# Relation attention with a residual layer norm: the mask is added by GpSimd instead of TensorE, and ScalarE takes over the row statistics

## The chip, the cores and the metric

The kernel runs on one core of a Trainium2 chip. The metric is the device time of one execution in microseconds. The kernel before took 755.88 us, the median of 3 runs (755.17 to 757.77). One more execution was profiled; its durations are those read below.

## The reference

For each of 16 graphs there are 1024 nodes with 256 features, `x[16, 1024, 256]`, and an adjacency matrix `adj[16, 1024, 1024]` of zeros and ones that is symmetric and has a full diagonal. Cut to what matters:

```
e_struct[i, j, r] = sum_d x[i, d] * x[j, d] * a_rel[r, d]
e_time[i, j, r]   = sum_t cos(adj[i, j] * time_w[t]) * t_rel[r, t]
e     = leaky_relu(e_struct + e_time, 0.2)
alpha = softmax_j( adj in 1..5 ? e[..., adj - 1] : -9e15 )
out   = layernorm(x + alpha @ x)        # over the 256 features, eps 1e-5
```

With this `adj` only relation 1 occurs, and the scores of one graph form a symmetric matrix. The kernel uses both facts; it checks them by a few bounds and has a general path for everything else, which doesn't run with these inputs.

## The kernel before, in words

A batch (one graph) is 8 tiles of 128 rows. Everything is one software pipeline over q, the index of a row tile, from 0 to 127. Each engine has a `step(q)` that issues its share of several stages at different distances: scores for row tile q+12, transposes of x for q+14, the mask conversion for q+4, the attention product for q-1 and so on. The first and the last 16 steps are written out; between them a hardware loop runs six times over 16 steps (two batches). Order on every engine is program order; engines meet through semaphores.

Scores (`multiply_scores`, L793). TensorE computes only the blocks on and below the diagonal, 36 of 64, with three fp32r products each for accuracy. ScalarE writes a steep copy to SBUF (`steep_scores`, L457), and VectorE combines it with the PSUM value into the leaky score and keeps the maximum (`leaky_scores`, L594). The blocks stay in `leaky`, in which two batches share the space of one triangle each.

Mask. SyncE loads a row tile of `adj`, and GpSimd turns it into `bits` in bf16, zero or minus 2 to the 80th (`convert`, L382). A DMA transpose gives `maskT` (L319). For row tile q with c = q mod 8, two halves of the transposed scores are put together in `probs`:

- blocks c to 7 are read straight from `leaky` by symmetry; VectorE adds `maskT` to them (`mask_scores`, L567);
- blocks 0 to c-1 lie in `leaky` the other way round. TensorE transposes each into the PSUM tile `ps_sT` (L789), and a second product, `bits` against a bf16 identity, adds its mask in PSUM (L790). These are 28 blocks per batch, 448 in all.

ScalarE takes the exponential of both halves (L446, L448), with the batch's negated maximum as bias. It rounds the result to `pT_hi` (L429), VectorE subtracts to get `pT_lo` (L572), and TensorE multiplies by x in 24 products with a column of ones beside x (`attend`, L824).

Rows. VectorE inverts the sum (L610), scales and adds x (`add_x`, L614), and computes mean and variance with `bn_stats` (L619) and `bn_aggr` (L623). Once per batch, spread over steps 3 and 4 in seven places per step, 12 small operations of 128x8 give the reciprocal root by Newton steps (`normaliser`, L515 to L524), and L640 gives the shift. GpSimd applies them to each tile (`apply_norm`, L396) in steps 5 to 7, three, three and two. GpSimd also splits x into `x_hi` and `x_lo` (`split_x`, L388 and L390). The last batch is normalised in two parts, shared by GpSimd and ScalarE.

GpSimd's order in a step is convert, split_x, apply_norm. Its `convert(q+4)` waits until the buffer of `bits` is free, by `sT_ready` of row tile q. On VectorE a step is: invert, add_x, bn_stats, on odd steps the lower part of x transposed (`lower_xT`, L578 and L581), bn_aggr, leaky_scores, lower_pT, mask_scores for q+2, with the normaliser's places between them.

Of the kernel before, what the change touches and what calls it, by code (L numbers as in the profile page):

```python
# [15 lines left out]
P = 128  # L16
# [64 lines left out]
def relation_attention(nc: bass.Bass, x: bass.AP, adj: bass.AP, a_rel: bass.AP, t_rel: bass.AP, time_w: bass.AP,  # L81
# [15 lines left out]
    with ExitStack() as ctx:  # L97
# [10 lines left out]
        ident_bits = sb("ident_bits", [P, P], BF16)  # L108
# [29 lines left out]
        stats = sb("stats", [P, PAIR, 6])  # L138
        moments = sb("moments", [P, 2, TILES, 2])
        rstd = sb("rstd", [P, 2, TILES])  # L140
# [52 lines left out]
        ident_bits_ready = sem("ident_bits_ready")  # L193
# [33 lines left out]
        stats_ready = sem("stats_ready")  # L227
# [141 lines left out]
        def _(pool):  # L369
# [4 lines left out]
            pool.wait_ge(ident_ready, 1)  # L374
            pool.tensor_scalar(ident_bits[:], ident[:], 1.0, 1.0, ALU.mult, ALU.mult).then_inc(ident_bits_ready, 1)

            def convert(j, loop):

                until_all(pool, loop, (adj_loaded[j % ADJ_SLOTS], 16 * (j // ADJ_SLOTS + 1), 16 * PAIR // ADJ_SLOTS),
                          (mask_turned[(j - BITS_SLOTS) % MASK_SLOTS], 16 * ((j - BITS_SLOTS) // MASK_SLOTS + 1), 16 * PAIR // MASK_SLOTS),  # L380
                          (sT_ready, (j - BITS_SLOTS) // TILES * (TILES - 1) + (j - BITS_SLOTS) % TILES, 2 * (TILES - 1)))
                pool.tensor_scalar(bits[:, j % BITS_SLOTS, :], adj_rows[:, j % ADJ_SLOTS, :], -1.0, MASKED, ALU.add, ALU.mult).then_inc(bits_ready, 1)  # L382

# [15 lines left out]
            def step(q, loop):  # L399
                if present(q + CONVERTED, loop):  # L400
# [17 lines left out]
        def _(act):  # L418
# [31 lines left out]

            def steep_scores(s, loop):
# [15 lines left out]
            def step(q, loop):  # L467
# [9 lines left out]
                if present(q + 1, loop):  # L477
                    exponentials(q + 1, loop)
                if q % 2 == 0 and present(q + PREP, loop):
                    raise_xT(q + PREP, loop)  # L480
# [23 lines left out]
            step(ALL + 1, None)  # L504
            apply_last(0)
# [6 lines left out]
        def _(dve):  # L512
            def newton_rsqrt(k, result, value, tmp):
                if k == 0:
                    return dve.tensor_scalar(value, value, EPS, None, ALU.add)  # L515
# [96 lines left out]
            def add_x(q, loop):  # L612
                until_all(dve, loop, (out_stored[q // TILES % 2], 32 * (q // PAIR), 32), (inv_ready, q + 1, PAIR))
                dve.scalar_tensor_tensor(out=y[:, q // TILES % 2, q % TILES, :], in0=ps_o[:, q % 2, 0:D], scalar=inv[:, q % PAIR:q % PAIR + 1],  # L614
                                         in1=x_rows[:, q % PAIR, :], op0=ALU.mult, op1=ALU.add).then_inc(y_ready, 1)

            def row_stats(q, loop):
                until(dve, y_ready, q + 1, loop, PAIR)
                dve.bn_stats(stats[:, q % PAIR, :], y[:, q // TILES % 2, q % TILES, :]).then_inc(stats_ready, 1)  # L619

            def row_moments(q, loop):
                until_all(dve, loop, (stats_ready, q + 1, PAIR))
                dve.bn_aggr(moments[:, q // TILES % 2, q % TILES, :], stats[:, q % PAIR, :]).then_inc(moments_ready, 1)  # L623

            def normaliser(q, place, loop):
# [11 lines left out]
                if k < NEWTON_OPS:  # L637
                    newton_rsqrt(k, rstd[:, half, :], var, newton[:]).then_inc(norm_step, 1)
                else:
                    dve.scalar_tensor_tensor(out=shift[:, half, :], in0=mean, scalar=-1.0, in1=rstd[:, half, :],  # L640
                                             op0=ALU.mult, op1=ALU.mult).then_inc(norm_ready, 1)

            def normaliser_of_last(part):
# [7 lines left out]
                dve.scalar_tensor_tensor(out=shift[:, 1, first:last], in0=mean, scalar=-1.0, in1=result,  # L651
                                         op0=ALU.mult, op1=ALU.mult).then_inc(norm_ready, 1)
# [16 lines left out]
            def step(q, loop):  # L669
# [5 lines left out]
                if present(q - 3, loop):  # L675
                    row_stats(q - 3, loop)
# [11 lines left out]
                if present(q - 3, loop):  # L688
                    row_moments(q - 3, loop)
# [21 lines left out]
            def general():  # L711
                with dve.Fori(0, B) as b:
                    with dve.Fori(0, TILES) as t:
# [33 lines left out]
                        dve.bn_stats(stats[:, 0, :], g_y).then_inc(g_stats_ready, 1)  # L747
                        dve.wait_ge(ident_ready, 1)
                        dve.wait_ge(g_stats_ready, g + 1)
                        dve.bn_aggr(moments[:, 0, 0, :], stats[:, 0, :]).then_inc(g_moments_ready, 1)  # L750
                        dve.wait_ge(g_moments_ready, g + 1)
                        for k in range(NEWTON_OPS):
                            newton_rsqrt(k, rstd[:, 0, 0:1], moments[:, 0, 0, 1:2], newton[:, 0:1]).then_inc(g_rstd_step, 1)
# [23 lines left out]
        def _(pe):  # L777
            pe.wait_ge(ident_ready, 1)
            pe.wait_ge(ident_bits_ready, 1)

            def transpose_scores(q, loop):
# [3 lines left out]
                until(pe, group_stored, (q // TILES + 1) * GROUPS, loop, 2 * GROUPS)  # L785
                until(pe, probs_ready, q, loop, PAIR)
                until(pe, bits_ready, q + 1, loop, PAIR)
                for a in range(c):
                    pe.matmul(ps_sT[:, a, :], block_at(half, c, a), ident[:], is_transpose=True, start=True, stop=False)  # L789
                    last = pe.matmul(ps_sT[:, a, :], bits[:, q % BITS_SLOTS, a * P:(a + 1) * P], ident_bits[:], start=False, stop=True)  # L790
# [115 lines left out]
```

## Time and profile before

| | |
|---|---|
| median of 3 runs | 755.88 us |
| profiled execution | 754.28 us, of which the span is 752.4 |
| granted TensorE clock, mean | 0.984 of full |
| VectorE: L572, 128 times | 168.3 us |
| VectorE: L619 and L623, 128 times each | 53.4 and 22.5 us |
| GpSimd: L382, L390, L396, L388 | 140.1, 130.7, 103.7, 70.7 us |
| TensorE: L789 and L790, 448 times each | 89.1 and 83.0 us |

Busy time is the time in which at least one instruction of an engine is under way. Matmuls overlap, so the sum of their durations is more than TensorE's time: what one costs is read from the distance between two starts (the pitch), not from its duration. The same holds to a smaller degree for the short instructions of VectorE. An instruction's duration also holds any time in which it was issued but could not yet work.

### The profile page before, as it was taken

How to read it: one execution, taken by the hardware profiler on the slowest of the kernel's cores; microseconds unless marked ns; L12 is line 12 of the kernel's file. 1: busy time of each engine (PE TensorE's matmuls, PEld its weight loads, DVE VectorE, ACT ScalarE, POOL GpSimd, SP SyncE). 2: the span in 40 equal slices, each digit the busy share in tenths (PEclk: the TensorE clock that was granted, in tenths of full speed). 3: DMA queues.
4: the chain of work that ended last, by engine and by line, in shares of the span. 5: the costliest groups of instructions: out<-in, count | busy, mean ns of one | idle time of the engine just before them, and what ended most of it. 6: DMA issues, size and time to landing. Idle time of an engine off the chain costs nothing.

```text
span 752.4 us, 18322 instructions
## 1 busy us (share of the span) xinstructions
PE 703.6 (94%) x5396; PEld 670.8 (89%) x5396; DVE 655.1 (87%) x1717; ACT 468.5 (62%) x761; POOL 441.5 (59%) x514
## 2 busy tenths in 40 slices
PE   3789999999999999899998999989998999999793
PEld 3679999999989999899998999989998999999793
DVE  2588999999979999799997999889997999999785
ACT  3577666767566676566665676666665567566461
POOL 1445558476654846558583674836657385666940
PEclk9999999999999999999999999999999999999998
DMA  2795748669584765748566495755848457474612
GB/s 70 230 257 153 205 147 230 203 152 257 161 214 143 208 203 153 225 161 227 183 189 180 161 244 171 228 148 155 251 146 256 142 178 230 145 234 138 179 45 79
DMA packets 149755, 136.98 MB, mean 182 GB/s; under 512 B 84160, under 2 KB 133312, under 8 KB 149696
## 3 DMA queue, kind: packets, MB, share of 16 engines
q1 hardware_dynamic: 147968, 136.35, 61.9%
q14 instruction: 42, 0.34, 0.2%
q8 instruction: 17, 0.28, 0.2%
q10 hardware_dynamic: 1728, 0.01, 0.1%
HBM read 100.67 MB, written 16.78 MB: 156 GB/s over the span
## 4 chain that ended last, share of the span: by engine, by line
PE 42%; DVE 33%; issue 16%; POOL 3%; DVEq 2%; ACT 2%; DMA 1%; POOLq 0%; ACTq 0%; SPq 0%
PE ps_o L824 22%; PE ps_scores L804 14%; DVE pT_lo L572 9%; DVE probs L567 6%; DVE ax_lo L581 4%; DVE stats L619 3%; PE ps_sT L789 3%; DVE leaky L594 3%; DVE y L614 2%; PE ps_x L814 2%; PE ps_sT L790 1%; DVE newton L521 1%; POOL y L396 1%; DVEq L284 1%; DVE xT_lo L578 1%
## 5 line engine op out<-in xcount | busy, mean ns | idle before, releaser
L824 PE MATMUL ps_o<-x_hi,pT_hi 128*128 128x258 f32 x1024 | 301.0, 294 | 4.1 <-POOL x_lo L390 4.1
L824 PE MATMUL ps_o<-x_hi,pT_lo 128*128 128x258 f32 x1024 | 291.7, 285 | 0.0
L824 PE MATMUL ps_o<-x_lo,pT_hi 128*128 128x258 f32 x1024 | 290.9, 284 | 0.0
L382 POOL TENSOR_SCALAR bits<-adj_rows 128x1024 bf16<-128x1024 int32 x128 | 140.1, 1095 | 215.8 <-PE ps_sT L790 182.3
L457 ACT ACTIVATE leaky<-ps_scores,steep_c 128x256 f32<-128x256 f32 (+2 forms) x192 | 111.5, 581 | 243.1 <-PE ps_scores L804 243.0
L824 PEld LDWEIGHTS ps_o<-x_hi,pT_hi 128*128 128x128 f32 x1024 | 196.2, 192 | 5.9 <-POOL x_lo L390 4.3
L824 PEld LDWEIGHTS ps_o<-x_lo,pT_hi 128*128 128x128 f32 x1024 | 196.5, 192 | 0.6
L824 PEld LDWEIGHTS ps_o<-x_hi,pT_lo 128*128 128x128 f32 x1024 | 195.4, 191 | 0.0
L572 DVE TENSOR_TENSOR pT_lo<-probs,pT_hi 128x1024 fp32r<-128x1024 f32 x128 | 168.3, 1315 | 2.2 <-ACT pT_hi L429 1.7
L804 PE MATMUL ps_scores<-xT_hi,ax_hi 128*128 128x384 f32 (+2 forms) x384 | 136.3, 355 | 21.6 <-DVE maxes L594 18.0
L429 ACT ACTIVATE pT_hi<-probs 128x1024 fp32r<-128x1024 f32 x128 | 134.6, 1051 | 19.9 <-PE ps_o L824 19.9
L390 POOL TENSOR_TENSOR x_lo<-x_rows,x_hi 128x256 fp32r<-128x256 f32 x128 | 130.7, 1021 | 10.7
L804 PE MATMUL ps_scores<-xT_hi,ax_lo 128*128 128x384 f32 (+2 forms) x384 | 133.4, 348 | 0.0
L804 PE MATMUL ps_scores<-xT_lo,ax_hi 128*128 128x384 f32 (+2 forms) x384 | 133.2, 347 | 0.0
L567 DVE TENSOR_TENSOR probs<-leaky,maskT 128x1024 f32<-128x1024 f32 (+7 forms) x128 | 107.8, 842 | 18.8 <-DMA maskT<-bits 3.0
L396 POOL TENSOR_SCALAR y<-y,rstd,shift 128x256 f32<-128x256 f32 x123 | 103.7, 851 | 33.1 <-DVE shift L640 19.2
L804 PEld LDWEIGHTS ps_scores<-xT_hi,ax_hi 128*128 128x128 f32 x384 | 73.7, 192 | 29.9 <-DVE maxes L594 16.7
L448 ACT ACTIVATE probs<-probs,neg_max 128x1024 f32<-128x1024 f32 (+7 forms) x128 | 98.9, 773 | 0.0
L388 POOL TENSOR_SCALAR x_hi<-x_rows 128x256 fp32r<-128x256 f32 x128 | 70.7, 552 | 45.7 <-PE ps_o L824 26.7
L789 PE MATMUL ps_sT<-ident,leaky 128*128 128x128 f32 x448 | 89.1, 279 | 0.0
L790 PE MATMUL ps_sT<-ident_bits,bits 128*128 128x128 bf16 x448 | 83.0, 221 | 0.0
L804 PEld LDWEIGHTS ps_scores<-xT_hi,ax_lo 128*128 128x128 f32 x384 | 73.7, 192 | 5.3
(69 smaller groups left out, 902.1 us busy)
## 6 DMA issues: line engine op xcount, KB each, us to landing
adj_rows<-in_adj_dram SPq DMA_DIRECT2D x128, 512.0 KB, 3.8
x_prep<-in_x_dram SPq DMA_DIRECT2D x64, 256.0 KB, 2.9
x_rows<-in_x_dram SPq DMA_DIRECT2D x64, 256.0 KB, 2.9
out_dram<-y SPq DMA_DIRECT2D x30, 512.0 KB, 3.9
maskT<-bits SPq DMA_TRANSPOSE x128, 2.8
out_dram<-y SPq DMA_DIRECT2D x1, 768.0 KB, 3.7
out_dram<-y SPq DMA_DIRECT2D x1, 256.0 KB, 3.6
a_cols<-in_L_gnn_a_rel_dram ACTq DMA_DIRECT2D x2, 2.5 KB, 3.5
```

What stands on the lines that cost most here:

```text
L382: pool.tensor_scalar(bits[:, j % BITS_SLOTS, :], adj_rows[:, j % ADJ_SLOTS, :], -1.0, MASKED, ALU.add, ALU.mult).then_inc(bits_ready, 1)
L390: pool.tensor_tensor(x_lo[:, half, c, 0:D], x_rows[:, g % PAIR, :], x_hi[:, half, c, 0:D].bitcast(F32), ALU.subtract).then_inc(x_lo_ready, 1)
L396: pool.tensor_scalar(y[:, half, c, :], y[:, half, c, :], rstd[:, half, c:c + 1], shift[:, half, c:c + 1], ALU.mult, ALU.add).then_inc(appl ...
L429: act.activation(pT_hi[:, q % 2, :, :], probs[:, q % 2, :, :], ACT.Copy).then_inc(pT_hi_ready, 1)
L448: act.activation(probs[:, q % 2, c:TILES, :], probs[:, q % 2, c:TILES, :], ACT.Exp, bias=neg_max[:, half:half + 1], scale=1.0).then_inc(pr ...
L457: act.activation(blocks_of_row(half, row, column, count), ps_scores[:, n % 2, 0:count * P].rearrange("p (c i) -> p c i", i=P), ACT.Relu, b ...
L567: dve.tensor_tensor(probs[:, q % 2, c:TILES, :], blocks_of_column(half, c), maskT[:, q % MASK_SLOTS, c:TILES, :], ALU.add).then_inc(masked ...
L572: dve.tensor_tensor(pT_lo[:, q % 2, :, :], probs[:, q % 2, :, :], pT_hi[:, q % 2, :, :].bitcast(F32), ALU.subtract).then_inc(pT_lo_ready, 1)
L789: pe.matmul(ps_sT[:, a, :], block_at(half, c, a), ident[:], is_transpose=True, start=True, stop=False)
L790: last = pe.matmul(ps_sT[:, a, :], bits[:, q % BITS_SLOTS, a * P:(a + 1) * P], ident_bits[:], start=False, stop=True)
L804: last = pe.matmul(target, left[:, row, d, :], right[:, half, d, columns], start=(d == 0 and m == 0), stop=(d == DC - 1 and m == 2))
L824: last = pe.matmul(ps_o[:, q % 2, 0:DS], left[:, q % 2, a, :], right[:, half, a, :], start=(a == 0 and m == 0), stop=(a == TILES - 1 and m ...
```

## The change

Two things are changed.

The mask of the blocks below the diagonal is now added before the transpose and not behind it. GpSimd gets `mask_row(q)`: it adds `bits` of row tile q to the c blocks of that row in `leaky`, in place, in one `tensor_tensor` with two SBUF inputs (c = 1 to 7; 128 to 896 elements per partition). It stands first in GpSimd's step, two row tiles ahead. It waits for all scores of the batch, for `bits` and for `masked_ready` of the row tile before, since mask_scores reads the same blocks unmasked. TensorE's transposes wait for the new semaphore `row_masked`, the bf16 products go, and `bits` is released by `row_masked` instead of `sT_ready`.

The row statistics are made another way. `add_x` gets an accumulator that sums the row. VectorE makes minus the mean from it (`row_mean`, one element per partition), and ScalarE computes the square of y minus mean with an accumulator (`row_squares(q-3)`, behind the exponentials and ahead of `raise_xT`). The first Newton operation divides by 256 as it adds epsilon. `bn_stats` and `bn_aggr` are gone from this path. Also gone is the bf16 identity with its setup.

```
 def mask_row(q, loop):                                   # GpSimd, new
     c, half = q % TILES, q // TILES % 2
     if c == 0:
         return
     until_all(pool, loop, (group_stored, (q // TILES + 1) * GROUPS, 2 * GROUPS),
               (masked_ready, q, PAIR), (bits_ready, q + 1, PAIR))
     row = blocks_of_row(half, c, 0, c)
     pool.tensor_tensor(row, row, bits[:, q % BITS_SLOTS, 0:c * P].rearrange("p (a j) -> p a j", j=P),
                        ALU.add).then_inc(row_masked, 1)

 def step(q, loop):                                       # GpSimd
+    if present(q + 2, loop):
+        mask_row(q + 2, loop)
     if present(q + CONVERTED, loop):
         convert(q + CONVERTED, loop)
...
 def row_squares(q, loop):                                # ScalarE, new
     half, c = q // TILES % 2, q % TILES
     until_all(act, loop, (mean_ready, q + 1, PAIR), (moments_ready, q, PAIR))
     act.activation(squares[:], y[:, half, c, :], ACT.Square, bias=moments[:, half, c, 0:1],
                    accum_out=moments[:, half, c, 1:2]).then_inc(moments_ready, 1)
...
 # ScalarE's step, behind exponentials(q + 1)
+    if present(q - 3, loop):
+        row_squares(q - 3, loop)
...
 # VectorE
-    in1=x_rows[:, q % PAIR, :], op0=ALU.mult, op1=ALU.add).then_inc(y_ready, 1)
+    in1=x_rows[:, q % PAIR, :], op0=ALU.mult, op1=ALU.add,
+    accum_out=row_sums[:, q % PAIR:q % PAIR + 1]).then_inc(y_ready, 1)
-def row_stats(q, loop):
-    until(dve, y_ready, q + 1, loop, PAIR)
-    dve.bn_stats(stats[:, q % PAIR, :], y[:, q // TILES % 2, q % TILES, :]).then_inc(stats_ready, 1)
-def row_moments(q, loop):
-    until_all(dve, loop, (stats_ready, q + 1, PAIR))
-    dve.bn_aggr(moments[:, q // TILES % 2, q % TILES, :], stats[:, q % PAIR, :]).then_inc(moments_ready, 1)
+def row_mean(q, loop):
+    until_all(dve, loop, (y_ready, q + 1, PAIR))
+    dve.tensor_scalar(moments[:, q // TILES % 2, q % TILES, 0:1], row_sums[:, q % PAIR:q % PAIR + 1],
+                      -1.0 / D, None, ALU.mult).then_inc(mean_ready, 1)
...
 # VectorE's step: row_stats(q - 3) goes; row_mean(q - 2) stands where row_moments(q - 3) stood
...
 # TensorE
 def transpose_scores(q, loop):
-    until(pe, group_stored, (q // TILES + 1) * GROUPS, loop, 2 * GROUPS)
+    until(pe, row_masked, q // TILES * (TILES - 1) + c, loop, 2 * (TILES - 1))
     until(pe, probs_ready, q, loop, PAIR)
-    until(pe, bits_ready, q + 1, loop, PAIR)
     for a in range(c):
-        pe.matmul(ps_sT[:, a, :], block_at(half, c, a), ident[:], is_transpose=True, start=True, stop=False)
-        last = pe.matmul(ps_sT[:, a, :], bits[:, q % BITS_SLOTS, a * P:(a + 1) * P], ident_bits[:], start=False, stop=True)
+        last = pe.transpose(ps_sT[:, a, :], block_at(half, c, a), ident[:])
     last.then_inc(sT_ready, 1)
```

## Rows read from the trace of the kernel before

**Rows 1.** The page, part 1: busy time, share of the span, instructions of each engine.

```profile
PE 703.6 (94%) x5396; PEld 670.8 (89%) x5396; DVE 655.1 (87%) x1717; ACT 468.5 (62%) x761; POOL 441.5 (59%) x514
```

**Rows 2.** Busy time by stretch: an ordinary batch, then one with a turn.

```profile
core 0: us, PE busy (x) PEld busy (x) DVE busy (x) ACT busy (x) POOL busy (x), PEclk, DMA share, GB/s
410.86:454.05 43.19, 43.19 (x340) 41.51 (x339) 40.26 (x107) 29.06 (x48) 28.99 (x32) 1.00 0.69 199
454.05:499.99 45.94, 43.92 (x341) 41.84 (x340) 40.44 (x106) 28.82 (x48) 28.07 (x32) 1.00 0.61 186
```

**Rows 3.** Waits: engine, tile and line, awaited; us in total, times, longest.

```profile
POOL bits L382 <- PE ps_sT L790: 182.3, 87, 6.2
```

**Rows 4.** Timeline of VectorE and GpSimd: start, us, engine, line, instruction.

```profile
388.65 1.04 POOL L382 TENSOR_SCALAR bits<-adj_rows 128x1024 bf16<-128x1024 int32 x1 [0.54 <-PE ps_sT L790]
388.98 1.79 DVE L572 TENSOR_TENSOR pT_lo<-probs,pT_hi 128x1024 fp32r<-128x1024 f32 x1
389.66 1.37 POOL L388 TENSOR_SCALAR x_hi<-x_rows 128x256 fp32r<-128x256 f32 x1
390.90 1.23 DVE L567 TENSOR_TENSOR probs<-leaky,maskT 128x1024 f32<-128x1024 f32 x1
...
415.24 1.08 POOL L390 TENSOR_TENSOR x_lo<-x_rows,x_hi 128x256 fp32r<-128x256 f32 x1
415.94 0.41 DVE L515 TENSOR_SCALAR moments<-moments 128x8 f32<-128x8 f32 x1
```

**Rows 5.** Lines L382, L388, L390, L396 of GpSimd: ns min/median/max, first and last start.

```profile
L382 POOL TENSOR_SCALAR bits<-adj_rows x128: 1035/1043/1841, 25.1 to 716.6; 128x1024 bf16<-128x1024 int32 x128
L388 POOL TENSOR_SCALAR x_hi<-x_rows x128: 397/404/1487, 13.9 to 709.5; 128x256 fp32r<-128x256 f32 x128
L390 POOL TENSOR_TENSOR x_lo<-x_rows,x_hi x128: 634/742/1737, 14.4 to 710.0; 128x256 fp32r<-128x256 f32 x128
L396 POOL TENSOR_SCALAR y<-y,rstd,shift x123: 547/557/1636, 113.5 to 747.2; 128x256 f32<-128x256 f32 x123
```

**Rows 6.** VectorE's L572 and L567 likewise, and L521's group (busy us, mean ns).

```profile
L572 DVE TENSOR_TENSOR pT_lo<-probs,pT_hi x128: 1187/1222/1906, 48.5 to 736.2; 128x1024 fp32r<-128x1024 f32 x128
L567 DVE TENSOR_TENSOR probs<-leaky,maskT x128: 293/826/1549, 42.3 to 730.4; 128x1024 f32<-128x1024 f32 x16, 128x896 f32<-128x896 f32 x16, 128x768 f32<-128x768 f32 x16, 128x640 f32<-128x640 f32 x16
L521 DVE TENSOR_TENSOR newton<-rstd 128x8 f32<-128x8 f32 x45 | 18.4, 410 | 0.1
```

**Rows 7.** Timeline of TensorE: transposes with mask, transposes of x alone.

```profile
387.27 0.28 PE L789 MATMUL ps_sT<-ident,leaky 128*128 128x128 f32 x1
387.44 0.28 PE L789 MATMUL ps_sT<-ident,leaky 128*128 128x128 f32 x1
...
388.30 0.61 PE L814 MATMUL ps_x<-ident,x_prep 128*128 128x128 f32 x4
```

**Rows 8.** Groups of instructions by line: VectorE's statistics and accumulator read.

```profile
L619 DVE BATCH_NORM_STATS2 stats<-y 128x6 f32<-128x256 f32 x128 | 53.4, 417 | 0.0
L623 DVE BATCH_NORM_AGGREGATE moments<-stats 128x2 f32<-128x6 f32 x128 | 22.5, 176 | 4.7 <-issue 1.7
L594 DVE DVE_READ_ACCUMULATOR2_ANT maxes<- 128x1 f32 x192 | 15.8, 83 | 0.0
```

**Rows 9.** Timeline of VectorE: L619 and the next start.

```profile
406.17 0.42 DVE L619 BATCH_NORM_STATS2 stats<-y 128x6 f32<-128x256 f32 x1
406.50 0.67 DVE L578 TENSOR_TENSOR xT_lo<-ps_x,xT_hi 128x512 fp32r<-128x512 f32 x1
```

**Rows 10.** ScalarE's L464 (ns min/median/max), and a table load's group.

```profile
L464 ACT ACTIVATE y<-y,shift,rstd x5: 584/585/600, 741.8 to 747.1; 128x256 f32<-128x256 f32 x5
L448 ACT ACT_TABLE_LOAD x1 | 1.3, 1283 | 0.0
```

**Rows 11.** Busy time by stretch (columns as in rows 2): step 5, then step 1.

```profile
381.70:387.00 5.30, 5.30 (x47) 5.23 (x46) 4.99 (x16) 2.74 (x5) 4.67 (x6) 1.00 0.71 192
405.40:410.80 5.40, 5.40 (x36) 5.29 (x35) 5.13 (x14) 2.90 (x5) 2.05 (x3) 0.83 0.54 161
```

More of the change, by code:

```diff
@@ L399, in step @@
             def step(q, loop):
+                if present(q + 2, loop):
+                    mask_row(q + 2, loop)
                 if present(q + CONVERTED, loop):
@@ L478, in step @@
                     exponentials(q + 1, loop)
+                if present(q - 3, loop):
+                    row_squares(q - 3, loop)
                 if q % 2 == 0 and present(q + PREP, loop):
@@ L504, in _ @@
             step(ALL + 1, None)
+            step(ALL + 2, None)
             apply_last(0)
@@ L614, in add_x, with row_mean @@
                 dve.scalar_tensor_tensor(out=y[:, q // TILES % 2, q % TILES, :], in0=ps_o[:, q % 2, 0:D], scalar=inv[:, q % PAIR:q % PAIR + 1],
[L615 to L623, printed above, removed]
+                                         in1=x_rows[:, q % PAIR, :], op0=ALU.mult, op1=ALU.add,
+                                         accum_out=row_sums[:, q % PAIR:q % PAIR + 1]).then_inc(y_ready, 1)
+            def row_mean(q, loop):
+                until_all(dve, loop, (y_ready, q + 1, PAIR))
+                dve.tensor_scalar(moments[:, q // TILES % 2, q % TILES, 0:1], row_sums[:, q % PAIR:q % PAIR + 1], -1.0 / D, None,
+                                  ALU.mult).then_inc(mean_ready, 1)
             def normaliser(q, place, loop):
@@ L650, in normaliser_of_last @@
                     dve.wait_ge(norm_step, (B - 1 + part) * NEWTON_OPS + (k + 1))
-                dve.scalar_tensor_tensor(out=shift[:, 1, first:last], in0=mean, scalar=-1.0, in1=result,
-                                         op0=ALU.mult, op1=ALU.mult).then_inc(norm_ready, 1)
+                dve.tensor_tensor(shift[:, 1, first:last], mean, result, ALU.mult).then_inc(norm_ready, 1)
             def check_batch(n, loop):
@@ L687, in step @@
                 normaliser(q, 3, loop)
-                if present(q - 3, loop):
-                    row_moments(q - 3, loop)
+                if present(q - 2, loop):
+                    row_mean(q - 2, loop)
                 normaliser(q, 4, loop)
@@ L784, in transpose_scores @@
                     return
-                until(pe, group_stored, (q // TILES + 1) * GROUPS, loop, 2 * GROUPS)
+                until(pe, row_masked, q // TILES * (TILES - 1) + c, loop, 2 * (TILES - 1))
                 until(pe, probs_ready, q, loop, PAIR)
-                until(pe, bits_ready, q + 1, loop, PAIR)
                 for a in range(c):
-                    pe.matmul(ps_sT[:, a, :], block_at(half, c, a), ident[:], is_transpose=True, start=True, stop=False)
-                    last = pe.matmul(ps_sT[:, a, :], bits[:, q % BITS_SLOTS, a * P:(a + 1) * P], ident_bits[:], start=False, stop=True)
+                    last = pe.transpose(ps_sT[:, a, :], block_at(half, c, a), ident[:])
                 last.then_inc(sT_ready, 1)
```

35 lines of the change are left out of this document (18 added, 17 removed).

## The prediction

> **What bounds the kernel now.** I read the page's head first: TensorE is busy 94% of the span, VectorE 87%, ScalarE 62%, GpSimd 59% [rows 1]. Two engines are near full, so the next view is the one by stretches. An ordinary batch of eight steps (from one reciprocal L610 to the eighth after it) takes 43.19 us and TensorE is busy for all of it; VectorE is busy 40.26 us, and the rest of its time is the short gaps between its instructions. The batch after it holds a turn of the hardware loop and takes 45.94 us [rows 2]. So TensorE and VectorE walk in step, neither with anything to give. GpSimd is busy 29 us of the 43 and is the only engine that seems to have room: over the whole span its mask conversion L382 waits 182.3 us for the transposes that release its buffer [rows 3]. ScalarE has room too.
>
> The question is whether GpSimd's room is real. The timeline of both engines says that it is partly not. GpSimd's convert L382 runs 388.65 to 389.69. VectorE's subtraction L572, with two SBUF inputs, is put at 388.98 with 1.79 us and ends at 390.77, 1.08 us after the convert's end; GpSimd's L388 starts at 389.66, takes 1.37 us and ends at 391.03, just after L572 [rows 4]. Undisturbed they take 1.22 and 0.40 [rows 5, 6]. Each waits until the other's whole instruction is over. A 128x8 `tensor_scalar` of VectorE does so too: L515 at 415.94 takes 0.41 and ends when GpSimd's L390 ends, at 416.32 [rows 4]. This is one resource, used in turns: I call it the shared port.
>
> The Trainium skill (SBUF — State Buffer, section "SBUF: two separate sides") gives the rule: the pair of ports is an exclusive lock, held for a whole instruction, between a GpSimd instruction and a VectorE instruction with two SBUF inputs or in a two-port mode. The rows above agree. By it GpSimd's wait for TensorE is not free time for whatever is put there.
>
> **The change, part by part.** Profiled execution: 754.28 us, 752.4 of it span; the median is 755.88. I work out changes and add them to the median, 1.6 above the profiled one. Fourteen batches run under full load; the last two, which multiply no new scores, and the ramp count little.
>
> *TensorE loses 28 bf16 products per batch.* A transpose with its mask product has a pitch of 0.17 us (387.27 to 387.44); four plain transposes of x take 0.61 together, and the last 0.27 or 0.28 of that is the length of one, so their pitch is 0.11 [rows 7]. Saving 0.06 x 28 = 1.7 us per batch: TensorE needs 41.5 instead of 43.2.
>
> *VectorE loses the statistics.* L619 takes 0.417 us, but the next instruction starts 0.33 after it (406.17 to 406.50) [rows 8, 9]; 8 x 0.33 = 2.6 us per batch. L623 (0.176) goes and `row_mean`, one element per partition, comes in its place at the same kind of price: nothing. `add_x` now has an accumulator, whose read takes 0.083 as the one of L594 does [rows 8]: 8 x 0.08 = 0.65 back. Net -2.0 us per batch. Bounds: -2.6 (the read hides in the wait for y) and -1.3 (`row_mean` must wait for add_x and its read, which follow directly on even steps).
>
> *ScalarE gains 8 squares per batch*, 128x256 from SBUF with a pointer bias. The nearest row, L464, takes 0.585 [rows 10]; bounds 0.4 and 0.8 (with a read of the accumulator). About 5 us per batch on an engine that is busy 29 of 43 [rows 2]: hidden. The squares stand behind the exponentials and ahead of raise_xT, which the next odd step's lower_xT reads; more than a microsecond lies between. At the very end the chain of the last tile grows by the mean, a hop and the square, less the L619 saved: +0.5 us, twice at most.
>
> *GpSimd gains `mask_row`, seven per batch*, of 128 to 896 elements. Not in the trace; nearest rows: two inputs, 256 elements, L390 0.634 at its shortest; one input, L388 0.397 for 256 and L382 1.035 for 1024 [rows 5]. The one-input pair gives 0.83 ns per element and 0.19 fixed; with that fixed part L390 gives 1.73 ns per element. So a row of c blocks takes 0.19 + 0.22c: 0.41 to 1.74, and the seven 7 x 0.19 + 28 x 0.222 = 7.5 us per batch. Bounds: 4.3 if it ran at the one-input rate; 9.1 if at the pace of L390's median of 0.742. I take 7.5, since L390 is the same kind of operation and its shortest is the one that nothing disturbed. The ident_bits setup goes, hidden by the loads.
>
> The Trainium skill (GPSIMD Engine Reference, section "Elementwise — side-by-side cycle accounting") has some 2.6 cycles per element for a two-input op at 1.2 GHz. By that estimate the 3584 elements cost 7.8 us and with the fixed parts 9.1; the trace's L390 is faster than the page, and the sum below goes by the trace.
>
> *The port.* Per batch GpSimd holds it 8 x (1.04 + 0.40 + 0.63 + 0.55) = 21.0 us [rows 5], VectorE 8 x 1.08 for L572 and, for L567, eight sizes between 0.29 and 1.23 less the same 0.14 of tail, 4.9 [rows 4, 6]; Newton's small ones about 1. Together 35.5 of 43.2. With mask_row 43.0 of 43.2. The port needs all of the present batch, before anyone waits in it badly. This undoes both savings: TensorE could go to 41.5 and VectorE to 41.2, the port can not.
>
> *What waiting costs.* Steps are numbered by q modulo 8. Where GpSimd is nearly full now, from step 5 on (busy 4.67 of 5.30), VectorE loses 0.57 on L572 of the next step [rows 4, 11]; with, by estimate, half of that in its neighbours I put the loss in such a step at 0.35 us. In step 1 GpSimd is busy 2.05 of 5.40 and nothing is lost [rows 11]. After the change steps 0 to 2 are as full as 5 to 7: +0.35 x 3 = 1.1. Steps 3 and 4 hold the Newton chain: L521 already takes 0.410 on average where so small an instruction (L623) takes 0.176 [rows 6, 8]. There `mask_row` (c = 5 and 6, 1.3 and 1.5 us) starts with the step, just ahead of the chain's operation at place 0, which stands in front of add_x: +1.0; the rest of the chain meets a GpSimd 1.4 times as loaded, +0.6; L572 and L567 there +0.6. Steps 5 to 7, where 1.74 us of mask_row pushes the applies against L572: +0.3. `row_mean`, if it needs the port: +0.2. Sum +3.8, net of -2.0: +1.8 us per batch, batch 45.0, in which the port is used to 95%. Bounds of the waits: +1.0 (GpSimd's pieces fall into VectorE's PSUM work, where add_x, leaky and lower_xT leave the port alone) and +6 (row_mean waits each time, and after each L572 a pending GpSimd instruction goes before L567).
>
> 14 x 1.8 = 25, tail +1: **782 us**.
>
> **Rivals.**
> *A, the port packs well.* VectorE's waits grow by 1.0 only and mask_row costs nearer 6: the batch is then 43.2 - 2.0 + 1.0 = 42.2, 14 us less: 742. For it: now GpSimd mostly waits for TensorE and falls in place by itself, and mask_row starts when L567 has just let the port go. Against: the port's sum of 43.0. This is the other side; it decides at waits of +2.0 per batch. By the Trainium skill's two-input price, 1.5 us more on the port per batch, this rival falls away.
> *B, gain and waits cancel*: 756.
> *C, GpSimd comes late.* It is one queue, and mask_row(q+2) stands in front, behind the applies of the step before. In step 5 it needs 1.74 + 2.07 + 1.65 = 5.5 us of port while VectorE leaves it 4.0 of 5.3; it is 1.5 behind, then some 2.4 by step 0. TensorE needs the row one step later. If the lag passes 2.6 us, TensorE waits for row_masked, ScalarE for TensorE: 1 us in two steps of eight, +2 per batch on top: 810. For it: the sum of [rows 5]. Against: steps 6 and 7 have hardly a row to mask.
> *D, Square needs its own table.* ScalarE's table load is 1.283 us [rows 10]; two per step would give some 41 us more per pair of batches on 58 + 10: 108 against 89, so some 900 us. Against: Relu, Copy and Exp already live together with no load inside the loop.
>
> **Numbers.** Forecast 0.50 (782); C 0.18 (810); D 0.02; B 0.08; A 0.22 (742). The likeliest case has its own range of 768 to 798. Both signs hold chance, so the range goes from A's 742 to 812. Faster by over 0.3% 0.22, within 0.3% (some 2.3 us, what a measurement tells from none) 0.08, slower 0.70.
>
> **What would show it.** Right: GpSimd busy over 85%, L390 and L388 with medians far over 0.74 and 0.40; L572, L567 and L521 longer; TensorE idle in ordinary batches, waiting for VectorE's leaky L594; L619's row gone with the batch yet over 44 us. A shows as an ordinary batch under 43 with L572 still near 1.3. C shows as TensorE's transposes waiting for mask_row. D as hundreds of table loads. The whole is wrong if mask_row runs well under 1.7 ns per element, or if GpSimd's waits on VectorE place its work so that L572 meets none.

## The result and the profile after

| | before | after |
|---|---|---|
| median | 755.52 us (754.01 to 757.77) | 790.66 us (788.53 to 792.57) |
| ratio | | 1.046, 95% interval 1.042 to 1.051 |
| span of the profiled execution | 752.4 us | 790.8 us |

The changed kernel is 35 us slower; 26 were forecast (782), with 768 to 798 as the likeliest case's range. First the page's line of busy times (busy us, share, instructions), to be held against [rows 1]:

```profile
PE 691.7 (87%) x4948; PEld 655.2 (83%) x4948; DVE 674.8 (85%) x1717; ACT 529.7 (67%) x1017; POOL 570.1 (72%) x625
```

Every engine but TensorE is busier in us, and none is near its span. TensorE, busy throughout an ordinary batch before, now idles. The stretches that answer to [rows 2], an ordinary batch and one with a turn of the loop (columns as there), show it:

```profile
428.76:474.51 45.75, 40.98 (x298) 39.12 (x297) 42.50 (x107) 31.93 (x62) 37.97 (x40) 0.96 0.65 174
474.51:523.21 48.70, 44.66 (x324) 42.20 (x324) 41.46 (x105) 33.16 (x65) 33.38 (x39) 1.00 0.65 184
```

TensorE is idle for 4.8 of 45.75 us. By the waits of this stretch 2.7 of them are waits for VectorE's leaky scores and 2.1 is one wait for GpSimd's `x_lo` (L400), at 469.93. Over the whole run that second wait was there once before and is there ten times after (engine, tile, line, awaited: us, times, longest):

```profile
PE ps_o L824 <- POOL x_lo L390: 4.1, 1, 4.1
PE ps_o L836 <- POOL x_lo L400: 19.7, 10, 2.3
```

In the loop it comes once in two batches. The granted clock of the stretch is 0.96, where it was 1.00; what this adds was not separated.

VectorE's busy time rose by 2.2 us (40.26 to 42.50) although an operation of 0.33 us per step was taken from it. So its remaining instructions became longer. The groups by line say which (busy us, mean ns of one | idle time before):

```profile
L538 DVE TENSOR_SCALAR rstd<-moments 128x8 int32<-128x8 int32 x15 | 15.6, 1038 | 0.0
L540 DVE TENSOR_SCALAR rstd<-rstd 128x8 int32<-128x8 int32 x15 | 14.6, 974 | 0.5
L542 DVE TENSOR_TENSOR newton<-rstd 128x8 f32<-128x8 f32 x45 | 7.1, 158 | 0.1
L545 DVE SCALAR_TENSOR_TENSOR rstd<-newton,rstd 128x8 f32<-128x8 f32 x45 | 24.1, 535 | 0.0
L623 DVE TENSOR_SCALAR spread_max<-ones,column_max 128x128 f32<-128x128 f32 x16 | 21.1, 1318 | 0.6
L679 DVE SCALAR_TENSOR_TENSOR good<-inv,good 128x8 f32<-128x8 f32 x16 | 12.0, 747 | 0.5
L593 DVE TENSOR_TENSOR pT_lo<-probs,pT_hi 128x1024 fp32r<-128x1024 f32 x128 | 185.6, 1450 | 3.6 <-ACT pT_hi L441 2.3
```

Eight numbers per partition take over a microsecond at L538. Three of the same operations before (now L538, L540 and L623):

```profile
L517 DVE TENSOR_SCALAR rstd<-moments 128x8 int32<-128x8 int32 x15 | 2.3, 153 | 0.0
L519 DVE TENSOR_SCALAR rstd<-rstd 128x8 int32<-128x8 int32 x15 | 2.6, 172 | 0.5
L602 DVE TENSOR_SCALAR spread_max<-ones,column_max 128x128 f32<-128x128 f32 x16 | 9.0, 561 | 0.6
```

Before, L545 took 266 and L679 took 223 ns; L542 fell, from the 410 of [rows 6] to 158. By the counts per batch that is 0.88 + 0.80 + 3 x 0.27 + 0.76 + 0.52 - 3 x 0.25 = 3.0 us. L593, which was L572, went from 168.3 to 185.6 us in all, 1.1 per batch. Less about 0.25 for mask_scores (107.8 to 103.8 us), VectorE's instructions grew by some 3.9 us per batch.

The timeline of GpSimd and VectorE (start, us, engine, line) shows what they wait for, in the middle of step 3 and in step 5:

```profile
433.61 1.40 POOL L391 TENSOR_TENSOR leaky<-leaky,bits 128x640 f32<-128x640 f32 x1
434.99 1.04 POOL L381 TENSOR_SCALAR bits<-adj_rows 128x1024 bf16<-128x1024 int32 x1
...
433.99 1.05 DVE L538 TENSOR_SCALAR rstd<-moments 128x8 int32<-128x8 int32 x1
435.07 0.98 DVE L540 TENSOR_SCALAR rstd<-rstd 128x8 int32<-128x8 int32 x1
...
447.78 1.91 POOL L391 TENSOR_TENSOR leaky<-leaky,bits 128x896 f32<-128x896 f32 x1 [2.97 <-DVE probs L588]
448.37 1.40 DVE L623 TENSOR_SCALAR spread_max<-ones,column_max 128x128 f32<-128x128 f32 x1
449.69 0.68 DVE L599 TENSOR_TENSOR xT_lo<-ps_x,xT_hi 128x512 fp32r<-128x512 f32 x1
```

L391 is mask_row. L538 starts 0.38 us behind it and ends at 435.04, 0.03 after it (435.01); L540 starts with the convert L381 and ends at 436.05, where the convert ends at 436.03. The spread of the maximum (448.37) ends at 449.77, mask_row of seven blocks at 449.69, and lower_xT can only start then. Each of the three short instructions costs VectorE what was left of a long one of GpSimd, 1.0 to 1.4 us.

**Where the 38 us of the two profiles lie.** Taken from one reciprocal of VectorE to the eighth after it, the ten batches of the loop from the fourth on are 2.0 us longer on average: ordinary ones +1.8, those with a turn +2.2. That is 20 us. The first reciprocal comes 1.6 later, the first three batches add 6.8 and the last two before the final one 10.1. The worst of all is the last of these, 38.62 before and 45.55 after. In its steps no scores are multiplied. GpSimd works without a pause from 727.5 to 752.5, and VectorE's mask and TensorE wait for what it makes. Here are the waits of after between 715 and 765 us (engine, tile, line, awaited: us, times, longest):

```profile
DVE probs L588 <- DMA maskT<-bits: 8.0, 2, 4.9
PEld ps_sT L802 <- POOL leaky L391: 4.9, 1, 4.9
PE ps_sT L802 <- POOL leaky L391: 4.7, 1, 4.7
```

and GpSimd's timeline in the step that took 8.96 us (3.56 before):

```profile
739.92 2.59 POOL L406 TENSOR_SCALAR y<-y,rstd,shift 128x256 f32<-128x256 f32 x3
742.47 0.42 POOL L391 TENSOR_TENSOR leaky<-leaky,bits 128x128 f32<-128x128 f32 x1
742.87 1.04 POOL L381 TENSOR_SCALAR bits<-adj_rows 128x1024 bf16<-128x1024 int32 x1
```

The shortest mask_row, 0.42 us of work, stands behind three applies. TensorE waits 4.7 us for it, with the attention product in its queue behind the transposes. Before, TensorE needed only `bits` and `x_lo` of GpSimd there; its one wait for `x_lo`, 4.1 us, lay at 711.5.

### The profile page after: what moved, and what is told of

Its sections match the earlier page's. It is cut to its first block, busy times and chain, and to the rows that moved or that the text cites. A ratio compares the mean times of both kernels' runs of the same rounds, so it can differ in the third digit from the quotient of the medians.

```text
span 790.8 us, 18164 instructions
## 1 busy us (share of the span) xinstructions
PE 691.7 (87%) x4948; PEld 655.2 (83%) x4948; DVE 674.8 (85%) x1717; ACT 529.7 (67%) x1017; POOL 570.1 (72%) x625
## 4 chain that ended last, share of the span: by engine, by line
DVE 43%; issue 21%; PE 21%; POOL 8%; ACT 3%; DVEq 2%; DMA 1%; POOLq 0%; ACTq 0%
DVE pT_lo L593 13%; PE ps_o L836 10%; PE ps_scores L816 8%; DVE probs L588 7%; DVE ax_lo L602 5%; DVE y L635 3%; DVE leaky L615 3%; DVE rstd L545 2%; POOL bits L381 2%; DVE xT_lo L599 2%; POOL y L406 2%; DVE rstd L538 2%; POOL leaky L391 2%; ACT pT_hi L441 1%; DVEq L285 1%
## 5 line engine op out<-in xcount | busy, mean ns | idle before, releaser
L836 PE MATMUL ps_o<-x_hi,pT_hi 128*128 128x258 f32 x1024 | 304.1, 297 | 25.3 <-POOL x_lo L400 19.7
L836 PE MATMUL ps_o<-x_hi,pT_lo 128*128 128x258 f32 x1024 | 295.1, 288 | 0.0
L391 POOL TENSOR_TENSOR leaky<-leaky,bits 128x128 f32<-128x128 f32 (+6 forms) x112 | 139.4, 1244 | 174.5 <-DVE probs L588 130.8
L836 PEld LDWEIGHTS ps_o<-x_lo,pT_hi 128*128 128x128 f32 x1024 | 199.8, 195 | 0.6
L836 PEld LDWEIGHTS ps_o<-x_hi,pT_lo 128*128 128x128 f32 x1024 | 198.8, 194 | 0.0
L593 DVE TENSOR_TENSOR pT_lo<-probs,pT_hi 128x1024 fp32r<-128x1024 f32 x128 | 185.6, 1450 | 3.6 <-ACT pT_hi L441 2.3
L381 POOL TENSOR_SCALAR bits<-adj_rows 128x1024 bf16<-128x1024 int32 x128 | 141.8, 1108 | 2.5 <-DMA adj_rows<-in_adj_dram 2.5
L400 POOL TENSOR_TENSOR x_lo<-x_rows,x_hi 128x256 fp32r<-128x256 f32 x128 | 119.5, 933 | 10.7
L588 DVE TENSOR_TENSOR probs<-leaky,maskT 128x1024 f32<-128x1024 f32 (+7 forms) x128 | 103.8, 811 | 23.8 <-DMA maskT<-bits 8.6
L816 PEld LDWEIGHTS ps_scores<-xT_hi,ax_hi 128*128 128x128 f32 x384 | 74.1, 193 | 59.9 <-DVE maxes L615 45.5
L398 POOL TENSOR_SCALAR x_hi<-x_rows 128x256 fp32r<-128x256 f32 x128 | 93.2, 728 | 20.6 <-DMA x_rows<-in_x_dram 20.6
L406 POOL TENSOR_SCALAR y<-y,rstd,shift 128x256 f32<-128x256 f32 x123 | 85.6, 704 | 7.1 <-DVE shift L669 7.1
L458 ACT ACTIVATE probs<-ps_sT,neg_max 128x128 f32<-128x128 f32 (+6 forms) x112 | 76.0, 679 | 7.1 <-PE ps_sT L802 4.1
```

Source lines behind the costliest of these rows:

```text
L391: pool.tensor_tensor(row, row, bits[:, q % BITS_SLOTS, 0:c * P].rearrange("p (a j) -> p a j", j=P), ALU.add).then_inc(row_masked, 1)
L398: pool.tensor_scalar(x_hi[:, half, c, 0:D], x_rows[:, g % PAIR, :], 1.0, 1.0, ALU.mult, ALU.mult).then_inc(x_hi_ready, 1)
L400: pool.tensor_tensor(x_lo[:, half, c, 0:D], x_rows[:, g % PAIR, :], x_hi[:, half, c, 0:D].bitcast(F32), ALU.subtract).then_inc(x_lo_ready, 1)
L406: pool.tensor_scalar(y[:, half, c, :], y[:, half, c, :], rstd[:, half, c:c + 1], shift[:, half, c:c + 1], ALU.mult, ALU.add).then_inc(appl ...
L588: dve.tensor_tensor(probs[:, q % 2, c:TILES, :], blocks_of_column(half, c), maskT[:, q % MASK_SLOTS, c:TILES, :], ALU.add).then_inc(masked ...
L593: dve.tensor_tensor(pT_lo[:, q % 2, :, :], probs[:, q % 2, :, :], pT_hi[:, q % 2, :, :].bitcast(F32), ALU.subtract).then_inc(pT_lo_ready, 1)
```

## Experiments

Times are medians; the ratio is to the kernel before, run beside it on the same chip, with its 95% interval. "Changed kernel" is the one of the change. The medians of the kernel before lie between 754.2 and 758.3 us in these rounds, so a difference between times of two rounds is uncertain by some us, and the ratios are the safer guide.

**Which half costs.** One kernel has the mask's part alone, with `bn_stats` and `bn_aggr` kept; the other has the statistics' part alone, with the bf16 products kept. Both are the diff ahead of the prediction, by halves.

> The kernel before with the mask change alone: mask_row on GpSimd, no bf16 products; bn_stats and bn_aggr stay on VectorE. Theory (shared port): VectorE keeps its 2.0 us of statistics per batch and gets all the waits of the changed kernel, so this is slower than the changed kernel, 805 to 820 us. Rival (the statistics on ScalarE cost the time, by later moments and xT): this keeps TensorE's saving and no cost, 745 to 756.

Measured 790.52 us, 1.047 (1.044 to 1.049), against a before of 754.17.

> The kernel before with the statistics change alone: add_x with accumulator, row_mean, ScalarE squares; the bf16 mask products stay. Theory: VectorE sheds 2 us per batch but TensorE is full at 43.2 us per ordinary batch, so little is gained, 742 to 754. Rival (the statistics change costs the time): 770 or more.

Measured 741.87 us, 0.983 (0.981 to 0.985). Its ordinary batch, columns as above:

```profile
404.77:446.81 42.04, 42.04 (x335) 40.58 (x334) 38.83 (x106) 32.23 (x63) 28.27 (x32) 1.00 0.71 206
```

Statistics on ScalarE save 12 us by themselves. Beside mask_row they save nothing in all: 790.52 with VectorE's statistics, 790.66 without. My sum (805 to 820) had the two as terms that add, and it missed by 15 us. In an ordinary batch of the mask-only kernel steps 3, 4 and 5 last 7.43, 6.75 and 5.98 us, in the changed kernel 7.68, 6.72 and 5.99: no shorter, with 0.33 us less to do in each. There several of VectorE's instructions go on only when a long one of GpSimd is over, so time saved ahead of them can turn into waiting. Over the loop the ordinary batches are 1.0 us shorter with the statistics moved (45.5 on average against 46.4), those with a turn 0.9 longer (48.6 against 47.7). The loss shows in step 1 of the batch above (6.70 against 5.62) and in the step behind it (6.23 against 4.90). TensorE's wait for `x_lo` lies just there, 2.12 us in the changed kernel and 1.64 with the mask alone. That is 0.5 us of it; the rest was not separated.

**What the mask costs in all.** mask_row and the waits for it are taken out of the changed kernel:

```
-                if present(q + 2, loop):
-                    mask_row(q + 2, loop)
...
-                until(pe, row_masked, q // TILES * (TILES - 1) + c, loop, 2 * (TILES - 1))
+                until(pe, group_stored, (q // TILES + 1) * GROUPS, loop, 2 * GROUPS)
```

> The changed kernel without mask_row and without its waits: the mask of the blocks below the diagonal is left out altogether. It shows what both savings are worth when nothing is put on GpSimd. Theory: VectorE at about 41 and TensorE at 41.5 us per ordinary batch, so 24 to 30 us under the kernel before, 725 to 735. Rival (TensorE's products were hidden or VectorE's statistics were): 750 or more.

Measured 715.97 us, 0.948 (0.945 to 0.951), under what was expected; an ordinary batch:

```profile
393.28:433.20 39.92, 39.92 (x304) 38.78 (x303) 37.39 (x106) 32.12 (x63) 27.02 (x29) 1.00 0.73 214
```

So mask_row costs 75 us (790.7 less 716.0), against the 26 that dropping the bf16 products gives (741.9 less 716.0). Both savings together are worth 3.27 us per ordinary batch. My two terms made it 41.5. The batch of 43.19, in which TensorE counted as busy all through, was no floor: with the same products it fell to 42.04 above.

**Does it matter whether GpSimd reads?** Two kernels differ in one line, the operation in mask_row. Both have it behind the convert, which carries its waits in the loop, and both leave the mask out. (A kernel with memsets into a tile of their own gave no time, as the tile did not fit into SBUF.)

```
-                pool.tensor_tensor(row, row, bits[...], ALU.add)
+                pool.tensor_scalar(row, row, 1.0, 1.0, ALU.mult, ALU.mult)     # first kernel
+                pool.memset(row, 0.0)                                          # second kernel
```

> The changed kernel; the row's addition of the mask is replaced by a one-input tensor_scalar by 1.0 on the same blocks, in place, some 0.3 to 0.9 us long, and stands behind convert, which carries its waits. It leaves out the mask of the blocks below the diagonal. It reads SBUF. Theory (shared port): about half of the mask row's port time remains, so a time between the kernel without any row operation (716) and the changed one (790): 735 to 765. It is the partner of the memset kernel. Rival (queue position and the waits for VectorE alone): same time as the memset kernel.

Measured 738.09 us, 0.978 (0.973 to 0.983).

> As the kernel with the one-input row operation, but the operation is a memset of the same blocks (0.2 to 0.85 us). It leaves out the mask and the scores of the blocks below the diagonal. It writes SBUF and reads nothing. The Trainium skill, SBUF — State Buffer, section 'SBUF: two separate sides', lets a two-input instruction of VectorE exclude only a GpSimd one that reads: by that rule this is much nearer to the kernel without a row operation, 718 to 735, while the partner is slower by 10 us or more. Rival (the queue and its waits): equal to the partner within 3 us.

Measured 737.29 us, 0.978 (0.974 to 0.982). The two are equal, and the lower time expected of the memset missed. Yet which instructions hold each other differs by the kind of partner. The timeline of the memset kernel:

```profile
430.19 1.54 DVE L595 TENSOR_TENSOR pT_lo<-probs,pT_hi 128x1024 fp32r<-128x1024 f32 x1
430.59 0.20 POOL L394 MEMSET leaky<- 128x128 f32 x1
430.76 1.23 POOL L400 TENSOR_SCALAR x_hi<-x_rows 128x256 fp32r<-128x256 f32 x1
```

and of its partner:

```profile
431.37 1.53 DVE L595 TENSOR_TENSOR pT_lo<-probs,pT_hi 128x1024 fp32r<-128x1024 f32 x1
431.80 1.26 POOL L394 TENSOR_SCALAR leaky<-leaky 128x128 f32<-128x128 f32 x1
```

Under VectorE's two-input subtraction the memset finishes in 0.20 us, and the operation that reads, on the same block, takes 1.26 and ends 0.16 after the subtraction. The Trainium skill (SBUF — State Buffer, section "SBUF: two separate sides") says this: a VectorE op with two SBUF inputs takes the ports only against a GpSimd op that reads SBUF, one in a two-port mode against any. The traces agree with both halves. VectorE's one-input spread of the maximum takes 1197 ns on average in the memset kernel and 467 in the other. In the memset kernel it stands behind the convert and then behind the memset too, and ends at 420.27, 0.08 after it:

```profile
418.36 1.04 POOL L383 TENSOR_SCALAR bits<-adj_rows 128x1024 bf16<-128x1024 int32 x1 [3.20 <-DVE probs L590]
...
419.00 1.27 DVE L625 TENSOR_SCALAR spread_max<-ones,column_max 128x128 f32<-128x128 f32 x1
...
419.35 0.84 POOL L394 MEMSET leaky<- 128x896 f32 x1
```

VectorE gains at some places and loses at others. The memset kernel spends 104.5 us on mask_scores where its partner spends 111.8, but 19.2 on the spread where its partner spends 7.5, and VectorE is busy for 628 us in both. The subtraction gains nothing on average (1334 and 1322 ns). The row's total also falls, from 89.2 to 58.9 us, without effect on the time.

**Are the short operations the price?** VectorE's small operations in the Newton chain, the spread of the maximum and the flags get a PSUM operand, since operations with one show no waits for GpSimd: the longest of 128 `add_x` took 486 ns, the median one 484. Nothing else changes, GpSimd's work least of all:

```
+        small_root = ps_small[:, 288:288 + TILES]
+        small_tmp = ps_small[:, 320:320 + TILES]
+        good = ps_small[:, 352:352 + TILES + 1]
+        ones_row = ps_small[:, 384:512]
...
-  dve.tensor_scalar(result.bitcast(I32), value.bitcast(I32), 1, None, ALU.logical_shift_right)
+  dve.tensor_scalar(small_root.bitcast(I32), value.bitcast(I32), 1, None, ALU.logical_shift_right)
-  dve.tensor_scalar(spread_max[:], ones[:], column_max[:, 0:1], None, ALU.mult)
+  dve.tensor_scalar(spread_max[:], ones_row, column_max[:, 0:1], None, ALU.mult)
```

> The changed kernel in full, but VectorE's small operations are given a PSUM operand so that fewer have two SBUF inputs or run from SBUF to SBUF: Newton's root and product pass through PSUM, spread_max reads its ones from PSUM, the batch check keeps its flags there. Theory (small operations of VectorE, fixed behind mask_row and convert by the port, are what the added row costs most): the waits of L538, L540, L545, L623 and L679 go, some 4 us of 46 per batch, of which a part comes back on lower_pT: 745 to 775. Rival (the large ones, lower_pT and mask_scores, carry the cost): no change, 785 to 795.

Measured 750.97 us, 0.996 (0.994 to 0.998): 40 us below the changed kernel. The groups of the same operations:

```profile
L554 DVE TENSOR_SCALAR ps_small<-moments 128x8 int32<-128x8 int32 x15 | 2.4, 162 | 0.0
L556 DVE TENSOR_SCALAR rstd<-ps_small 128x8 int32<-128x8 int32 x15 | 2.5, 166 | 0.5
L640 DVE TENSOR_SCALAR spread_max<-ps_small,column_max 128x128 f32<-128x128 f32 x16 | 5.6, 351 | 0.6
L558 DVE TENSOR_TENSOR ps_small<-rstd 128x8 f32<-128x8 f32 x45 | 17.3, 385 | 0.1
L561 DVE SCALAR_TENSOR_TENSOR rstd<-ps_small,rstd 128x8 f32<-128x8 f32 x45 | 7.3, 163 | 0.0
```

1038, 974, 1318 and 535 ns became 162, 166, 351 and 163. L558, whose two inputs are both still in SBUF, kept waiting (385), though it writes to PSUM. GpSimd has the same work as in the changed kernel (586 us busy, 570 there), and 40 us have gone. So the port's sum did not limit the changed kernel. But here it is close to doing so. This kernel's ordinary batch:

```profile
406.31:449.36 43.05, 40.40 (x299) 38.91 (x298) 38.64 (x107) 32.00 (x62) 39.17 (x39) 0.96 0.65 182
```

GpSimd is busy for 91% of it. By the two timelines, GpSimd or one of VectorE's two large operations with two SBUF inputs (L605 and L610 there) is under way in 41.6 of the 43.05 us; in the changed kernel's batch it is 41.8 of 45.75.

> The kernel with the statistics change alone (741.9), with the same small operations off the port. Theory: VectorE loses the 1 us per batch that these wait today, but TensorE is full at about 43 us per ordinary batch, so 730 to 742; a version that beats both kernels. Rival (no gain since TensorE sets the time): 740 to 744.

Measured 741.99 us, 0.984 (0.979 to 0.988), the same as 741.87 without the edit. Where GpSimd has no mask_row the short operations cost nothing; the edit is no gain in itself, it takes away a cost that mask_row brings.

**Does the place of mask_row count?** In GpSimd's step it moves from the front to behind the convert, in the changed kernel and in the one above with the PSUM operands:

```
-                if present(q + 2, loop):
-                    mask_row(q + 2, loop)
                 if present(q + CONVERTED, loop):
                     convert(q + CONVERTED, loop)
+                if present(q + 2, loop):
+                    mask_row(q + 2, loop)
```

> The changed kernel with one line moved: mask_row stands behind convert and not ahead of it in GpSimd's step. Same work, same port time. Theory (what costs is which GpSimd instruction VectorE's small operations stand behind): L538, L540 and L623 would now meet convert first and the row second, so the waits change places but stay: 780 to 795. Were the position of the row what costs, 745 to 765.

Measured 776.98 us, 1.027 (1.023 to 1.031), 14 below the changed kernel and a little better than expected.

> The changed kernel with VectorE's small operations off the port (751.0) and mask_row behind convert. Theory: with the small operations gone the row only meets lower_pT, and a later start puts it nearer to it: 750 to 765. Rival (the earlier convert feeds the mask's DMA sooner and GpSimd packs better): 740 to 748.

Measured 750.33 us, 0.993 (0.990 to 0.995), as with mask_row in front (750.97). With the short operations off the port the order no longer counts. In the changed kernel it decides which of them stands behind a long instruction: L540 fell from 974 to 325 ns, L538 stayed at 1045. Other things moved too: mask_scores rose from 103.8 to 126.0 us in all, and TensorE's waits for `x_lo` fell from 19.7 to 9.8 us. So the 14 us are not the short operations' alone.

**Which rows?** Rows 1 to 4 (10 of 28 blocks) are masked in steps 7, 0, 1 and 2, rows 5 to 7 (18 blocks) in steps 3, 4 and 5, where the Newton chain and the spread of the maximum lie. One kernel lets GpSimd mask the former only, one the latter only; the other rows keep their bf16 products.

```
+LAST_MASKED = 4
...
-                if c == 0:
+                if not 0 < c <= LAST_MASKED:
                     return
...
+                    if c <= LAST_MASKED:
+                        last = pe.transpose(ps_sT[:, a, :], block_at(half, c, a), ident[:])
+                    else:
+                        pe.matmul(ps_sT[:, a, :], block_at(half, c, a), ident[:], is_transpose=True, start=True, stop=False)
+                        last = pe.matmul(ps_sT[:, a, :], bits[:, q % BITS_SLOTS, a * P:(a + 1) * P], ident_bits[:], start=False, stop=True)
```

> The changed kernel, in which GpSimd masks only rows 1 to 4 of each batch (steps 7, 0, 1, 2); rows 5 to 7, whose mask_row starts steps 3, 4 and 5, get their mask by the bf16 products again. Theory (the cost sits in steps 3 to 5, where VectorE's small operations are fixed behind the long rows): nearly all of it goes, 742 to 755. Rival (the port's total decides): rows 1 to 4 carry 10 of 28 blocks, so a third of the difference between the statistics alone (742) and the changed kernel (790) stays: 757 to 765.

Measured 727.39 us, 0.961 (0.958 to 0.965), well under what was expected. Its ordinary batch:

```profile
397.35:438.95 41.60, 41.60 (x326) 40.18 (x325) 38.98 (x106) 32.54 (x63) 30.07 (x36) 1.00 0.71 201
```

and, of its groups by line, two of the short operations:

```profile
L543 DVE TENSOR_SCALAR rstd<-moments 128x8 int32<-128x8 int32 x15 | 8.1, 541 | 0.0
L628 DVE TENSOR_SCALAR spread_max<-ones,column_max 128x128 f32<-128x128 f32 x16 | 4.6, 289 | 0.6
```

The first of them still waits (541 ns, 153 in the kernel before), but TensorE is busy through all of this batch.

> GpSimd masks rows 1 to 4 only (727.4), and VectorE's small operations go off the port besides. Theory: those operations still lose about 1.3 us per batch there (L549, L547, L543, L545, L684), some of which is on VectorE's path: 718 to 727. Rival (TensorE sets the time, as with the statistics alone, where the same edit gained nothing): 725 to 730.

Measured 726.87 us, 0.959 (0.956 to 0.962). The PSUM operands add nothing here.

> The other half: GpSimd masks only rows 5 to 7 (18 of the 28 blocks, at the start of steps 3, 4 and 5), rows 1 to 4 get their mask by bf16 products. The small operations are on the port. Theory (the cost sits where VectorE's small operations stand behind a long row): most of the changed kernel's cost is here, 768 to 790. Rival (the port's total decides, so cost goes by blocks): between the short rows' 727 and the changed kernel's 790 at two thirds of the blocks, 745 to 765.

Measured 771.90 us, 1.017 (1.014 to 1.021), against a before of 758.25. By the ratios, with the statistics alone (0.983) as the base, ten blocks on GpSimd gain 2.1% or 16 us and eighteen lose 3.5% or 26 us. A price per block or per element gives one sign to both; the place in the step pattern can give both signs. The rows also differ in the length of one mask_row (0.4 to 1.2 us against 1.4 to 1.9), which the split does not tell from the place. All 28 lose 6.3% or 48 us, more than the two parts together (26 less 16), so the rows also act on each other. That was not taken apart.

The kernel with the short rows on GpSimd and the statistics on ScalarE beats both kernels: 727 us, 4% under before.

## The prediction, point by point

**TensorE's and VectorE's savings were mis-sized.** The steps "TensorE needs 41.5" and VectorE 41.2 put a floor at 41.5. Without any mask of those blocks the batch is 39.92. The pitch of 0.06 per bf16 product was too little or the union of busy time too generous a measure: from 42.04 to 39.92 it is 2.1 us for 28 products, 0.076 each.

**ScalarE hidden: held.** The square took 501 ns and its read of the accumulator 193, in place of the 585 put down, and the kernel with this half alone gained. The mean of one element was never held in this kernel (135/144/155 ns), so the +0.2 for it was not there. add_x's read took 82 ns, as said.

**mask_row, 7.5 us per batch: too small.** It took 8.7. The groups by line and form:

```profile
L391 POOL TENSOR_TENSOR leaky<-leaky,bits 128x896 f32<-128x896 f32 x16 | 30.5, 1906 | 44.6 <-DVE probs L588 35.6 <-issue 9.0
L391 POOL TENSOR_TENSOR leaky<-leaky,bits 128x128 f32<-128x128 f32 x16 | 6.8, 427 | 13.9 <-issue 13.9
```

From these, 1479 ns for 768 elements, 1.93 ns per element, waits included, where 1.73 was taken; the smallest (0.41) was met.

**"The port needs all of the present batch": not what limited this kernel.** It led to GpSimd busy over 85% (it is 72% of the span and 83% of the batch above, and waited 131 us for VectorE's mask_scores, as the idle time in the row above shows in part), and to L388 and L390 with medians far over 0.40 and 0.74. They are now L398 and L400:

```profile
L398 POOL TENSOR_SCALAR x_hi<-x_rows x128: 397/406/1383, 14.3 to 748.5; 128x256 fp32r<-128x256 f32 x128
L400 POOL TENSOR_TENSOR x_lo<-x_rows,x_hi x128: 634/741/1763, 14.8 to 749.0; 128x256 fp32r<-128x256 f32 x128
```

These are the medians of before. And the kernel with the PSUM operands carries the same load on GpSimd in 43.05 us per batch and 40 us less in all. That batch is about as long as the port's sum of 43.0, which the prediction set beside a batch that it put at 45.0.

**What waiting costs: the sum was nearly right, most of its terms were not.** +3.8 forecast, some 3.9 measured; per batch +1.8 forecast, +2.0 measured. The +1.0 for the chain's operation at the head of steps 3 and 4 is the term that names the true mechanism, and it was the one understated: the short ones cost 3.0, where 1.0 and 0.6 stood. The steps 0 to 2 and 5 to 7, and L572 beside them, were given 2.0 and took 1.1 with L593. L521 was to grow and shrank, since its neighbour L540 now takes the wait. That waits and savings add was shown false by the kernel with the mask alone. The sum holds nothing that tells this kernel from the one with mask_row behind the convert (777) or the ones with the PSUM operands (751 and 750). That it came near 790.7 and not near those is in part luck.

**"The last two and the ramp count little", tail +1: wrong, and most of the remaining gap.** The loop's ten batches came to 20 us against 18 forecast; the rest of the 38 lies ahead of them and behind.

**Rivals.** A (the port packs well, 742) fell. With the short operations off the port the batch came to 43.05 and the time to 751, near A's 42.2 and 742. C (GpSimd late, 810) fell as it was put: the trace has one wait of TensorE for row_masked in the whole run, 4.7 us at the tail. But its root, that GpSimd comes late, is there in another form, in the ten waits for `x_lo` (19.7 us). The forecast's sum had no term for them. In the two kernels with the PSUM operands TensorE waits 15.6 and 5.6 us for `x_lo` and 11.0 and 17.4 us for mask_row. D fell; there are three table loads in all. Of the signs named, TensorE idle and waiting for VectorE's leaky scores was seen, in the waits of after (18.0 us in 18 times before):

```profile
PEld ps_scores L816 <- DVE maxes L615: 45.5, 37, 2.2
PE ps_scores L816 <- DVE maxes L615: 43.3, 44, 2.0
```

That the short operations behind long GpSimd instructions carry 40 of the 49 us that mask_row costs beside the statistics (38 of 48 by the ratios) is shown by the PSUM operands, with the kernel without mask_row as the control, where the same edit changes nothing. The order and the split of the rows fit it. What makes up the rest (751 against 716 without mask) was not separated. Candidates are the nearly full port, TensorE's waits for `x_lo` and mask_row (26.6 us in that kernel) and VectorE's wait for the mask's DMA (18.5 us, 8.6 in the changed kernel). It also stays open why all 28 blocks lose more than the two groups of rows do singly.

## What to carry to other kernels

When work goes to GpSimd, adding up the port's time is not enough; look at which VectorE instruction starts while the new one runs. Either can lose the whole rest of GpSimd's instruction: for the long L593 that is a part of its own length (1450 ns for 1315), for an eight-element one several times it (1038 for 153). Give the short ones a PSUM operand, or put GpSimd's long pieces where VectorE works on PSUM, or move only the pieces that fall there (here ten of 28 blocks: 16 us gained instead of 48 lost). Look for what else GpSimd makes that comes late, here `x_lo`. And ask of the pipeline's last batch, in which the steps are short, whether the loaded engine still keeps up.

## What the runs showed of the hardware that I had not expected

- A VectorE operation on 128x8 with one SBUF input and an SBUF output is held for all that is left of a GpSimd instruction (L538, 1038 ns on average; 162 with a PSUM output). row_mean, on a single element per partition, was not (155 ns at most in 128 of the changed kernel). In the memset kernel single-element ones took up to 0.87 us, each behind an instruction that was itself held, and ended with it.
- A PSUM output does not free an operation with two SBUF inputs (L558, 385 ns); a PSUM input does (L561, 163 with it and 535 without).
- A GpSimd memset runs through VectorE's two-input operation (0.20 us inside 1.54), and holds VectorE's one-input spread of the maximum, which ends with it (1197 ns on average, the wait behind the convert included).
- VectorE's saved time can be worth nothing: moving the statistics gained 12 us alone and none beside mask_row (790.52 and 790.66). Steps 3 to 5 did not get shorter; what the ordinary batches gained, those with a turn gave back.
